# Steps of TensorE that GpSimd waits for ahead of 17 gathers, and pads zeroed tile by tile on VectorE

## What was changed

Ahead of 17 of the last gathers GpSimd waits for a named step of TensorE, on the semaphore that this step raises in any case (`10.3:g3`: before gather 3 of unit 10 for dot product step 3). The pads of all four tiles are zeroed by VectorE, one memset for each tile, the first in the middle of the lookups, three between the first copies of dot products; before, GpSimd zeroed one tile and VectorE three at their start. The layers are written over a list of batches, which has one tile each; outputs of layers 2 and 3 move to other columns of the same bank.

```diff
+    WATCH = {tuple(int(n) for n in w.split(":")[0].split(".")): (w.split(":")[1][0], int(w.split(":")[1][1:]))
+             for w in """9.2:g0 10.0:g1 10.1:g2 10.3:g3 11.1:g4 11.2:g5 12.0:g6 12.2:g7 12.3:a0 13.0:a1 13.1:a2 13.2:a3
+        13.3:g8 14.2:g9 14.3:b1 15.2:g10 16.0:a4""".split()}
...
-    DVE_PLAN = steps("""l0 o2 l1 o8 l2 o11 l3 l4 o9 l5 o14 l6 l7 o8 l8 o5 l9 o16 l10 o9 z0 z1 z2 z3 z4 z5 a0 z6 z7 a1 z8 b0
...
+    DVE_PLAN = steps("""l0 o2 l1 o8 l2 o11 l3 l4 o9 l5 o14 q0 l6 l7 o8 l8 o5 l9 o16 l10 o9 z0 q1 z1 q2 z2 q3 z3 z4 z5 a0 z6
...
-            nc.gpsimd.memset(featT[:, 0:ZEROED_P, :, :, F:FS], 0.0).then_inc(pads_zeroed_p, 1)
             pool.wait_ge(idx_in, 16)
             for k, (t, a, b) in enumerate(units):
                 if k >= FU:
                     pool.wait_ge(units_transposed, k - FU + 1)
                 for i, f in enumerate(slots[a:b]):
+                    if (k, i) in WATCH:
+                        kind, n = WATCH[k, i]
+                        pool.wait_ge({"g": gram_done, "a": l1_done, "b": l2_done}[kind], n + 1)
                     nc.gpsimd.indirect_dma_start(
...
+                if v == 0:
+                    pe.wait_ge(pads_zeroed, t + 1)
                 if n == 0:
-                    pe.wait_ge(pads_zeroed_p, 1)
-                    pe.wait_ge(pads_zeroed_v, 1)
...
+            def zero_pads(t):
+                nc.vector.memset(featT[:, t, :, :, F:FS], 0.0).then_inc(pads_zeroed, 1)
...
-            nc.vector.memset(featT[:, ZEROED_P:TILES, :, :, F:FS], 0.0).then_inc(pads_zeroed_v, 1)
```

More of the change, by code:

```diff
@@ L98, in dlrm_program, with samples_of @@
     last = TILES - 1
+    BATCHES = [(0,), (1,), (2,), (3,)]
+    WIDEST = max(len(tiles) for tiles in BATCHES)
+    def samples_of(n):
+        tiles = BATCHES[n]
+        return slice(P * tiles[0], P * (tiles[-1] + 1)), P * len(tiles)
+    WATCH = {tuple(int(n) for n in w.split(":")[0].split(".")): (w.split(":")[1][0], int(w.split(":")[1][1:]))
+             for w in """9.2:g0 10.0:g1 10.1:g2 10.3:g3 11.1:g4 11.2:g5 12.0:g6 12.2:g7 12.3:a0 13.0:a1 13.1:a2 13.2:a3
+        13.3:g8 14.2:g9 14.3:b1 15.2:g10 16.0:a4""".split()}
     CH = 3
@@ L104, in dlrm_program @@
     WEIGHTS = 6
-    ZEROED_P = 1
     POOL_PACKS, ACT_PACKS = 5, 0
@@ L122, in dlrm_program @@
     ACT_PLAN = steps("""h0 i0 i1 h1 h2 i2 h3 e0 i3 h4 e1 y0 i4 h5 e2 i5 e3 k h6 h7 h8 y1 i6 e4 i7 e5 y2 h9 y3 i8 e6 h10 i9
-        e7 e8 y4 y5 e9 e10 z0 y6 z1 z2 y7 z3 z4 y8 z5 y9 z6 y10 a0 y11 z7 a1 z8 z9 b0 c0 y12 y13 a2 y14 z10
-        a3 z11 y15 z12 z13 z14 b1 z15 a4 a5 b2 c2 a6 a7 b3""")
-    DVE_PLAN = steps("""l0 o2 l1 o8 l2 o11 l3 l4 o9 l5 o14 l6 l7 o8 l8 o5 l9 o16 l10 o9 z0 z1 z2 z3 z4 z5 a0 z6 z7 a1 z8 b0
-        z9 a2 z10 a3 z11 y16 z12 z13 b1 z14 c1 z15 a4 a5 b2 a6 a7 b3 c3""")
+        e7 e8 y4 y5 e9 f z0 y6 z1 z2 y7 z3 z4 y8 z5 y9 z6 y10 a0 y11 z7 a1 z8 z9 b0 c0 y12 y13 a2 y14 z10 a3
+        z11 y15 z12 z13 z14 b1 z15 a4 a5 b2 c2 a6 a7 b3""")
+    DVE_PLAN = steps("""l0 o2 l1 o8 l2 o11 l3 l4 o9 l5 o14 q0 l6 l7 o8 l8 o5 l9 o16 l10 o9 z0 q1 z1 q2 z2 q3 z3 z4 z5 a0 z6
+        z7 a1 z8 b0 z9 a2 z10 a3 z11 y16 z12 z13 b1 z14 c1 z15 a4 a5 b2 a6 a7 b3 c3""")
     SP_PLAN = steps("""w0 w1 w2 w3 w4 k w5 w6 w7 w8 w9 m p0 p1 p2 p3""")
@@ L133, in dlrm_program @@
     fills = [({"s": "e", "t": "y"}[kind], n) for kind, n in PE_PLAN if kind == "s" or kind == "t" and n >= EARLY]
-    copies = {"act": [x for x in ACT_PLAN if x[0] in "eyk"], "dve": [x for x in DVE_PLAN if x[0] in "eyk"]}
+    copies = {"act": [x for x in ACT_PLAN if x[0] in "efyk"], "dve": [x for x in DVE_PLAN if x[0] in "efyk"]}
+    HALVED = LK - 1
     def copier(x):
@@ L148, in dlrm_program @@
     assert in_order(PE_PLAN, "g") == list(range(NG * TILES))
-    assert in_order(PE_PLAN, "a") == list(range(N1 * TILES))
+    assert in_order(PE_PLAN, "a") == list(range(N1 * len(BATCHES)))
     assert in_order(ACT_PLAN, "h") == in_order(DVE_PLAN, "l") == list(range(len(splits)))
@@ L187, in dlrm_program @@
         b2c = sb("b2c", [P, N2])
-        h1 = sb("h1", [P, N1, P])
-        h2 = sb("h2", [P, N2, P])
+        h1 = sb("h1", [P, N1, WIDEST * P])
+        h2 = sb("h2", [P, N2, WIDEST * P])
         y = sb("y", [1, B])
@@ L212, in dlrm_program @@
         minus_first_made = sem("minus_first_made")
-        pads_zeroed_p = sem("pads_zeroed_p")
-        pads_zeroed_v = sem("pads_zeroed_v")
+        pads_zeroed = sem("pads_zeroed")
         hi_made = sem("hi_made")
@@ L262, in transposed, with layer_out @@
             return psX[fills.index(("y", k)) % 2]
+        def layer_out(bank, n, place):
+            _, width = samples_of(n)
+            return psL[bank][:].rearrange("p o b -> p (o b)")[:, place * width:(place + 1) * width]
         def pack(eng, t, m, done):
@@ L309, in _ @@
                     pack_tile(n)
-            sp.wait_ge(y_made, TILES)
+            sp.wait_ge(y_made, len(BATCHES))
             sp.dma_start(y_out.rearrange("b o -> o b"), y[0:1, :]).then_inc(y_out_done, 16)
@@ L342, in bank_free @@
                     pe.wait_ge(fcopied[copier(former)], copied(former))
-                    if former == ("e", LK - 1):
-                        rest = ("e", LK)
+                    if former == ("e", HALVED):
+                        rest = ("f", 0)
                         pe.wait_ge(fcopied[copier(rest)], copied(rest))
@@ L394, in tile_written @@
                 needed = [("y", k) for k in range(len(units)) if units[k][0] == t] + [("k", 0)]
-                needed += [("e", q) for q in range(LK if t == 0 else LK + 1)]
+                needed += [("e", q) for q in range(LK)] + [("f", 0)] * (t > 0)
                 for engine in ("act", "dve"):
@@ L424, in layer_1 @@
             def layer_1(n):
-                t, o = divmod(n, N1)
+                k, o = divmod(n, N1)
+                tiles = BATCHES[k]
+                cols, _ = samples_of(k)
                 if n == 0:
@@ L428, in layer_1 @@
                     pe.wait_ge(bottom_in, 16)
-                bank = (o + t) % 2
-                if o == 1 and t >= 1:
-                    pe.wait_ge(y_made, t)
+                bank = (o + k) % 2
+                if o == 1 and k >= 1:
+                    pe.wait_ge(y_made, k)
                 if o >= 2:
[L433 to L436, removed]
+                    pe.wait_ge(h1_read[bank], 2 * k + o // 2)
+                out = layer_out(bank, k, o // 2)
+                nc.tensor.matmul(out, w1b[:, P * o:P * (o + 1)], bottomT[:, cols], start=True, stop=False)
                 if o == 0:
[L438 to L443, removed]
+                    for t in tiles:
+                        others = POOL_PACKS + ACT_PACKS if t == last else 0
+                        pe.wait_ge(packed[t], 16 * (PACKS - others))
+                        if t == last and POOL_PACKS:
+                            pe.wait_ge(packed_by_pool, 16 * POOL_PACKS)
+                        if t == last and ACT_PACKS:
+                            pe.wait_ge(packed_by_act, 16 * ACT_PACKS)
                 for c in range(CH):
-                    done = nc.tensor.matmul(out, w1z[:, c, P * o:P * (o + 1)], zT[0:KZ, t, c, :],
+                    done = nc.tensor.matmul(out, w1z[:, c, P * o:P * (o + 1)], zT[0:KZ, tiles[0]:tiles[-1] + 1, c, :],
                                             start=False, stop=(c == CH - 1))
@@ L449, in layer_2, with layer_3 @@
             def layer_2(n):
-                t, o = divmod(n, N2)
-                first, second = (h1_a, h1_v) if t % 2 == 0 else (h1_v, h1_a)
+                k, o = divmod(n, N2)
+                _, width = samples_of(k)
+                first, second = (h1_a, h1_v) if k % 2 == 0 else (h1_v, h1_a)
                 if o == 0:
-                    pe.wait_ge(first, 2 * (t + 1))
+                    pe.wait_ge(first, 2 * (k + 1))
                 for c in range(N1):
                     if (o, c) == (0, 1):
-                        pe.wait_ge(second, 2 * t + 1)
+                        pe.wait_ge(second, 2 * k + 1)
                     elif (o, c) == (0, N1 - 1):
-                        pe.wait_ge(second, 2 * (t + 1))
-                    done = nc.tensor.matmul(psL[(o + t) % 2][:, 2, :], w2[:, c, P * o:P * (o + 1)],
-                                            h1[:, c, :], start=(c == 0), stop=(c == N1 - 1))
+                        pe.wait_ge(second, 2 * (k + 1))
+                    done = nc.tensor.matmul(layer_out((o + k) % 2, k, 0), w2[:, c, P * o:P * (o + 1)],
+                                            h1[:, c, 0:width], start=(c == 0), stop=(c == N1 - 1))
                 done.then_inc(l2_done, 1)
-            def layer_3(t):
+            def layer_3(k):
+                _, width = samples_of(k)
                 for c in range(N2):
-                    pe.wait_ge(h2_made[(c + t) % 2], t + 1)
-                    done = nc.tensor.matmul(psL[t % 2][:, 3, :], w3[:, c:c + 1].to_broadcast([P, P]), h2[:, c, :],
-                                            start=(c == 0), stop=(c == N2 - 1))
```

(55 more changed lines are left out.)

## What the kernel has to compute

```
e = stack([tbl_f[ids[:, f]] for f in range(26)], axis=1)      # 512 x 26 x 128
all_emb = concatenate([bottom_output[:, None, :], e], axis=1)
z = einsum('bfd,bgd->bfg', all_emb, all_emb)[:, triu(27, k=1)] # 351 pairs
h = concatenate([z, bottom_output], axis=1)
h = maximum(h @ W_top1 + b_top1, 0)     # 479 -> 512
h = maximum(h @ W_top2 + b_top2, 0)     # 512 -> 256
y = h @ W_top3                          # 256 -> 1
```

## Where the time went without the edit

| what | value |
|---|---|
| median of 3 runs (lowest, highest) | 131.97 us (131.75, 140.87) |
| the profiled execution's own time, its span | 132.38 us, 130.6 us |
| TensorE matmuls busy | 108.4 us, 83% of the span |
| VectorE, ScalarE busy | 61.8 us, 53.1 us |
| GpSimd, 64 gathers | 67.3 us busy, 3.3 us to 100.4 us |
| chain that ended last: TensorE, "another core or an unknown queue" | 71%, 14% |
| mean granted clock of TensorE | 0.948 |
| pads: VectorE memset of three tiles | 2.64 us to 4.30 us |
| the conversion of the ids after it | begins 4.22 us |

### Profiler output for the unedited kernel

The page is one execution under the profiler, slowest core; times in us unless marked ns, Lnnn a source line. Parts: engine busy times, 40 slices in busy tenths (PEclk is TensorE's granted clock), DMA queues, the critical chain, the costliest instruction groups (busy, mean ns, idle before and its releaser), DMA issues.

```text
span 130.6 us, 1962 instructions
## 1 busy us (share of the span) xinstructions
PE 108.4 (83%) x702; PEld 96.0 (74%) x702; DVE 61.8 (47%) x145; ACT 53.1 (41%) x97; POOL 71.4 (55%) x78
## 2 busy tenths in 40 slices
PE   0499999994999999899700999609999999999993
PEld 0277868883766888699600989509999999999892
DVE  5799999938599996031202040005113332542220
ACT  4447575174899136332302073005042273351121
POOL 4777788877678587757777247837373000007000
PEclk9999999999999999999995559995999999999999
DMA  4899959813999501211221211211321001002000
GB/s 80 238 254 207 261 182 215 232 53 64 271 287 341 97 20 43 65 40 40 60 57 44 73 39 54 60 40 39 85 57 41 6 0 33 24 8 53 8 0 1
DMA packets 7482, 12.31 MB, mean 94 GB/s; under 512 B 3421, under 2 KB 4357, under 8 KB 7473
## 3 DMA queue, kind: packets, MB, share of 16 engines
q1 hardware_dynamic: 5200, 7.78, 22.4%
q0 software_dynamic: 2208, 4.36, 12.7%
q10 hardware_dynamic: 64, 0.07, 0.4%
HBM read 11.40 MB, written 0.00 MB: 87 GB/s over the span
## 4 chain that ended last, share of the span: by engine, by line
PE 71%; another core or an unknown queue 14%; DVE 5%; ACT 4%; issue 4%; ACTq 0%
PE psG L417 18%; PE psX L375 15%; PE psX L376 14%; PE psL L445 8%; PE psL L459 6%; PE psL L435 3%; PE psL L354 2%; DVE z L605 2%; PE psX L390 2%; PE psG L390 2%; PE psL L467 1%; ACT hi L520 1%; ACT featT L510 1%; DVE featT L630 1%
## 5 line engine op out<-in xcount | busy, mean ns | idle before, releaser
L329 POOL DMA_INDIRECT feat<-in_tbl,idx x64 | 67.3, 1051 | 31.0 <-issue 18.9
L417 PE MATMUL psG<-featT 128*123 128x108 f32 x256 | 32.5, 286 | 7.7 <-DVE z L605 6.2
L417 PEld LDWEIGHTS psG<-featT 128*123 128x123 f32 x256 | 31.2, 202 | 8.9 <-ACT z L533 6.9
L375 PE MATMUL psX<-onehot,hi 125*128 125x512 f32 x82 | 33.7, 411 | 2.2 <-ACT hi L520 1.7
L376 PE MATMUL psX<-onehot,lo 125*128 125x512 f32 x82 | 32.7, 399 | 0.0
L599 DVE TENSOR_SCALAR onehot<-ids_rel 125x512 fp32r<-125x512 f32 x82 | 29.8, 430 | 2.1 <-issue 1.5
L605 DVE COPY z<-psG 27x216 f32<-27x216 f32 x32 | 12.2, 383 | 27.7 <-PE psG L417 16.1
L510 ACT ACTIVATE featT<-psX 128x512 f32<-128x512 f32 (+2 forms) x21 | 17.0, 826 | 13.3 <-PE psX L376 11.9
L533 ACT ACTIVATE z<-psG 27x216 f32<-27x216 f32 x32 | 10.8, 339 | 27.4 <-PE psG L417 16.9
L375 PEld LDWEIGHTS psX<-onehot,hi 125*128 125x128 f32 x82 | 15.9, 194 | 7.6 <-issue 4.1
L376 PEld LDWEIGHTS psX<-onehot,lo 125*128 125x128 f32 x82 | 16.0, 195 | 3.1
(11 more groups left out here) (31 smaller groups left out, 56.0 us busy)
## 6 DMA issues: line engine op xcount, KB each, us to landing
whole<-in_tbl SPq DMA_DIRECT2D x8, 448.0 KB
feat<-in_tbl,idx POOLq DMA_INDIRECT x64, 2.6
w1z<-in_w_pairs SPq DMA_DIRECT2D x1, 768.0 KB
whole<-in_tbl SPq DMA_DIRECT2D x1, 560.0 KB
w<-in_W SPq DMA_DIRECT2D x1, 512.0 KB
whole<-in_tbl SPq DMA_DIRECT2D x2, 224.0 KB
whole<-in_tbl SPq DMA_DIRECT2D x8, 52.0 KB
bottomT<-in_bottom_t SPq DMA_DIRECT2D x1, 256.0 KB
```

The costliest lines, as they stand in the source:

```text
L329: nc.gpsimd.indirect_dma_start(feat[:, k % FU, i, :], None, tables[f - 1], bass.IndirectOffsetOnAxis(idx[:, t, f - 1:f], 0)).then_inc(rows ...
L375: nc.tensor.matmul(out, hi[:, q % PB, r, :], onehot[:, c % RV, :], start=(r == 0), stop=False)
L417: done = nc.tensor.matmul(psG[n % 2][0:FS * (GS - 1) + F, g // GB, (g % GB) * GS * F:(g % GB + 1) * GS * F], later, four[:, :, 0:F], start ...
```

## Measured

The kernel now needs 3.1% less time.

The changed kernel took 130.51 us (median of 10 runs, 127.48 to 135.80), the kernel before on the same chips 132.51 us (131.75 to 140.87). The ratio is 0.969, 95% interval 0.963 to 0.975: faster by about 3%. The ratio is taken over undisturbed runs alone; the medians of all runs are 1.5% apart, since only four executions of the changed kernel took 127.48 to 129.36 us and the other six 129.91 to 135.80 us. The two traces are therefore compared from that step on.

What follows compares the result with a forecast made beforehand. From 54 us on TensorE was taken to set the end, standing still twice on held-up signals. Sum: 132.0 - 3 (first hole) - 4.8 (second) - 2 (clock) - 0.3 (memsets) + 1 (slack) = 122.9 us; predicted 123 us, range 117.5 to 130.5 us.

Steps and rivals of the forecast that it cites:

- the first hole of TensorE: TensorE's 6.21 us idle before a dot product step, with step 3's signal held up; GpSimd's wait shrinks it by about 3 us.
- the hole of 4.79 us before layer 1: TensorE's second idle stretch; waits for layer 1 stop GpSimd at about 80 to 82 us, removing nearly all 4.8 us.
- a clock that no longer falls to half: After the first hole, steps up to 80 us and after 88 us lost about 5.6 us; some 2 us regained.
- GpSimd's lost slack: Pauses cost GpSimd 2 to 3 us; gathers land 5 us and more early, so the slack takes back about 1 us.
- the moved memsets: At the start, where the split of the first table is due as well: a gain of at most 0.3 us.
- The rival that pauses would only delay rows: Signals held whether GpSimd issues or not; TensorE waits for rows, about 135 us; slower by over 2% given 0.10.

## Afterwards

### Why the prediction was right in its mechanism and too large in its sum

The main cause, outright: GpSimd's gathers, issued one behind the other, hold up TensorE's completion signals for up to 8.8 us, and the new waits stop GpSimd at those points, so that the signals come out 1.3 to 1.8 us after its last gather. With the waits alone the kernel took 0.971 of the time before; with the waits left out and the moved pads kept, 0.997 (interval across 1); with waits that never block, 1.004; without the late gathers, 0.882. The changed kernel itself took 0.969 (0.963 to 0.975).

- The forecast said that the waits shrink the first hole of TensorE by about 3 us. Right: 6.21 us became 3.40 us in the changed kernel's trace and 4.04 us with the waits alone.
- It said that the hole of 4.79 us before layer 1 goes, because the waits for layer 1 stop GpSimd ahead of it. The hole went: no idle time is left there in either trace. But the wait that came in time was another. In the changed kernel's trace it was the one for dot product step 6, which stopped GpSimd until 82.83 us; in the kernel with the waits alone the one for step 7 (0.98 us, until 77.39 us). The waits for layer 1's first two products did not block in either.
- It counted 2 us from a clock that no longer falls to half. Worked out from the granted clock in half-microsecond stretches from the first dot product step on, TensorE lost 4.9 us of matmul time to the half clock before, 3.3 us with the waits alone and 5.1 us in the changed kernel's trace. So 1.5 us came back with the waits alone and nothing in the changed kernel's trace, where half-clock stretches moved from behind the old holes to behind the new ones (a step at 96.38 us took 3.40 us). The forecast put the loss before at 5.6 us; the matmul rows of that stretch come to 5.1 us more than at full clock (61.86 us and 56.72 us).
- It let GpSimd's lost slack take back 1 us. This is the step that failed: it looked at the two holes as all there was. A hold arises where gathers run back to back, and it costs time once TensorE has no work in hand. With the waits alone TensorE lost 0.86 us to late rows, 0.46 us to late packed products and 0.7 us more between its own steps than before, 2.0 us together, and another 1.6 us inside its matmul rows, nearly all of it in the one step that faltered during a hold (3.3 us of rows in place of 1.87 us, at full clock for the most part): 3.6 us in place of 1 us. In the changed kernel's trace new holes of 1.92 us and 1.81 us opened at 96 us and 106 us, and the stretch gained 3.0 us in all.
- It gave the moved memsets at most 0.3 us of gain. The ratio with the waits left out shows none (0.997). Ten executions each of the three kernels that have the rest of the change spread widely: 8.3 us (the changed kernel), 6.2 us (its waits left out) and 4.8 us (its waits never blocking). On the chip that ran the last two, four executions with the waits alone lay within 1.1 us, and 19 of the kernel before within 2.9 us. What lengthens the long ones is open, and with it whether the rest of the change costs time. The sum also began at 54 us, with nothing for the lookups, where the changed kernel's trace lost 5.2 us.

The sum for the kernel with the waits alone, from its trace: 2.2 us (first hole), 4.8 us (second) and 1.5 us (clock) gained, 2.0 us and 1.6 us given back, others 0.2 us lost: 4.7 us, where the stretch from the first dot product step on went from 76.30 us to 71.55 us. (The trace of the kernel before is from another chip; the kernel with the waits left out, on the same chip as the waits alone, has 76.40 us there. The medians on that chip are 4.3 us apart.) The forecast of 9.1 us had 3 + 4.8 + 2 + 0.3 - 1. Its range (117.5 to 130.5 us) missed the median of 130.51 us by a hair, and on which side of the bound it fell is chance: it hangs on how many of the ten executions were long ones. The likeliest time of 123 us was missed by far, even by the shortest execution (127.48 us): the interval of the ratio puts the gain at 3.3 to 4.9 us. The rival that pauses would only delay rows was not empty either: seven pauses set without regard to TensorE removed the long holds between 60 and 90 us and still made the kernel 1.0% slower, because TensorE then waited 4.20, 2.68 and 3.76 us for rows. The new waits block only while a signal is outstanding; that this is why they win is argued and not shown, since the two kernels also pause at different gathers.

Shown: that the gathers are needed for the holds, that stopping them ends a hold, that a wait that passes does not end one, and that as many bytes moved by plain DMAs of SyncE do not cause one. Not shown: what inside the chip holds the signals, and why a hold begins at one gather and not at another.

### What to carry to other kernels

Where several engines take up TensorE's results in the same instant and microseconds after the last matmul, with "remote" as the releaser, look at whether GpSimd was issuing gathers without a break. A wait of GpSimd on the step that should be done costs nothing that the ratio shows when it passes (1.004, interval across 1) and ends the hold when it blocks; but the pauses come out of the time for the gathers, so put them only where rows are early, and expect the hold to turn up at the next uncovered run of gathers. The larger prize is to have fewer gathers beside TensorE's work: without the late ones, or with plain DMAs of SyncE in their place, the kernel takes 0.88 of the time. Neither of these two fetches the rows that the ids ask for, so they say what there is to gain, not how.

### What the runs showed of the hardware

- The signal of a finished matmul can be seen up to 8.8 us late while GpSimd issues indirect DMAs every 1.25 us, by ScalarE, VectorE and GpSimd at once (8.1 us before, 8.3 us with the waits left out, 8.8 us with waits that never block); without the gathers it is seen after 0.04 us.
- With GpSimd stopped, a hold ended 1.3 to 1.8 us after the end of the last gather's row, about when that gather lands (median 2.6 us from issue to landing, 0.94 us of it on GpSimd). The Trainium skill, "Perfetto Trace Analysis", section "DMA Instruction — SWDGE (GPSIMD)", ends such a row where the descriptors are written, not where the data has landed; the gap of about 1.7 us here agrees.
- The hold of step 3 also ended without a pause, after 8.1 to 8.8 us, with gathers still being issued every 1.25 us; and some steps beside gathers were not held at all (those at 60.87 us in the kernel whose pauses do not look at TensorE).
- In a long hold TensorE itself slowed down: in the kernel with the waits alone one step took 4.2 us, 91.03 to 95.25 us, in place of 1.9 us. Its rows show two gaps of 0.46 us in which it waited for nothing that the trace names, and the granted clock was 1.00 until 94 us.
